# One round of units in four with samples on partitions, its sums made by ScalarE

## The chip, the cores and the metric

One core of a Trainium2 chip runs the whole program in one launch. The metric is the device time of an execution in microseconds (us); the median of three is 481.1 us (480.73 to 481.41). The program owns the five engines: TensorE (PE; PEld is its weight load), VectorE (DVE), ScalarE (ACT), GpSimd (POOL) and SyncE (SP), which issues bulk DMAs. Each engine works through its own list in order; semaphores tie the lists together.

## The reference

For 1024 samples, 32 embedding rows of 64 numbers are gathered, one from each table. For every pair (i, j) of features, i < j, there is a 64x64 matrix K_p, and the network reads the number x_i K_p x_j. With the 32 plain sums and 16 dense numbers these 496 products go through a three-layer perceptron.

```python
e = stack([tbl_f[ids[:, f]] for f in range(32)], axis=1)       # (1024, 32, 64)
z = sum(e, -1)                                                # (1024, 32)
outer = einsum('bpd,pde,bpe->bp', e[:, II], kernels, e[:, JJ]) # (1024, 496)
h = concatenate([z, outer, dense_ctx], axis=1)
h = maximum(h @ W_top1 + b_top1, 0)    # 544 -> 512
h = maximum(h @ W_top2 + b_top2, 0)    # 512 -> 256
y = h @ W_top3                         # 256 -> 1
```

All data is fp32.

## The kernel before

**Tiling.** The samples go in 4 blocks of 256 (`W`), and the features in 16 pairs (2m, 2m+1). A *pair* step takes the gathered rows of a feature pair (`x_nat`, samples on partitions), transposes them on PE (L430) into `xt_ps`, and ACT copies that into `x2` (L342), where the 2x64 numbers of the pair lie on partitions and the samples along the free dimension. DVE sums the same gathered rows over their 64 numbers (L385).

**Units.** A unit (a, m) stands for the four products of features 2a, 2a+1 with 2m, 2m+1 (m = None: two products inside pairs a and a+1). Two units make one step of the plan, called *unit* s there; in this text u0 to u63 are these steps of a block. For each, PE multiplies K by `x2` into one of three slots of `t_ps` (L450 on the upper, L452 on the lower 64 rows, side by side), so that a column is a sample and a row an (e of feature j). DVE multiplies the 128x1024 result by `x2` of the other features (L404, L400 for m = None) into a slot of `prod`. What is left is a sum over 64 partitions. Two steps are a *round* (round r is u2r and u2r+1), and PE sums a round by 4 multiplications (in 8 passes) with a 0/1 matrix into `z_ps` (L468, `sum_round`). Sixteen rounds (a *generation*, two in a block) fill `z_ps`, and ACT copies it to `z_sb` (L360).

**Order.** One list, `plan`, is written by a loop with assumed costs (a unit step 0.95, a round of sums 1.0, a pair 0.4, one pair every 5.0 us), and every engine goes through it in that order. A batch of sums is put in as soon as `units - 3 >= 2 * (rounds of the batch and before)`: three unit steps after its last one. Batches have 4, 3, 3, 3 and 3 rounds in a generation. POOL gathers a pair by four indirect DMAs (L315) into one of 8 slots. `x_other` copies on ACT (L350) serve the steps with m = None (u3, u15, u35, u63 of a block) and are put in at most three steps ahead.

**Waits that matter here.** PE may issue step s when the product of step s-3 is done (three `t_ps` slots); DVE needs a free slot of `prod` (16); a pair's transposes need the copy of the pair before, since `xt_ps` is one buffer; a generation's first sums need the copy of `z_ps`.

**End.** After the last unit step PE runs layer 1 for the first half of the samples (from L504), then the last three rounds of sums, then the rest of the perceptron.

Of the kernel before, what the change touches and what calls it, by code (L numbers as in the profile page):

```python
# [6 lines left out]
F = 32  # L7
# [43 lines left out]
Z_TILES = GENS * SUB + 1  # L51
LAST_Z = Z_TILES - 1
K_CHUNK = 8
K_CHUNKS = UNITS // K_CHUNK
# [23 lines left out]


def runs(ms):  # L80
# [12 lines left out]
def build(nc, ids, tables, kmat, dense_t, w1, b1, w2, b2, w3, out):  # L93
    fp32, i32 = mybir.dt.float32, mybir.dt.int32
    ALU = mybir.AluOpType
    RELU = mybir.ActivationFunctionType.Relu

    T_SLOTS = 3
    P_SLOTS = 16
    X_SLOTS = 16 // CHUNKS  # L100
    X_BLOCKS = 2
# [4 lines left out]
    K_AHEAD = 2  # L106
    SUM_BATCHES = [4, 3, 3, 3, 3]
    assert sum(SUM_BATCHES) == ROUNDS_A_Z

    with ExitStack() as ctx:  # L110
# [21 lines left out]
        w3_sb = sb("w3_sb", [PART, N2])  # L132
        y_sb = sb("y_sb", [1, B])

        h1_sb = k_sb[:, 0:N1 * B].rearrange("p (n b) -> p n b", b=B)
        h2_sb = k_sb[:, N1 * B:(N1 + N2) * B].rearrange("p (n b) -> p n b", b=B)

        t_ps = ctx.enter_context(nc.psum_tensor("t_ps", [PART, T_SLOTS, 2 * HB], fp32))
# [14 lines left out]
        s_prod = sem("prod_ready")  # L153
        s_sum = sem("sum_rounds_done")
        s_xsum = sem("embedding_sums_done")
        s_xsumt = sem("embedding_sums_transposed")
# [9 lines left out]
        ALL_S = BLOCKS * S  # L166
        ALL_ROUNDS = BLOCKS * ROUNDS
        ALL_INNER = [s for s in range(ALL_S) if SUPERS[s % S][0][1] is None]
# [13 lines left out]
        plan = []  # L182
        now, units, rounds, pairs, others, batches, due, summed = 0.0, 0, 0, 0, 0, 0, 0, 0
        while units < ALL_S:
            if pairs < PAIRS and now >= FIRST + EVERY * (pairs + 1) and units >= (pairs // NF - 1) * S:
                plan.append(("pair", pairs))
                pairs += 1
                now += PAIR
                due += pairs % NF == 0
            elif pairs_needed(units) <= pairs:  # L190
                while others < len(ALL_INNER) and ALL_INNER[others] <= units + OTHER_LEAD and \
                        pairs_needed(ALL_INNER[others]) <= pairs + 1:
                    plan.append(("other", ALL_INNER[others]))
                    others += 1
                plan.append(("unit", units))
                units += 1
                now += UNIT
                if units - SUM_LAG >= A_ROUND * (rounds + SUM_BATCHES[batches % len(SUM_BATCHES)]):
                    for _ in range(SUM_BATCHES[batches % len(SUM_BATCHES)]):
                        plan.append(("sum", rounds))  # L200
                        rounds += 1
                        now += ROUND
                    batches += 1
# [8 lines left out]
        while rounds < ALL_ROUNDS:  # L212
            plan.append(("sum", rounds))
            rounds += 1

# [3 lines left out]
        for what, n in plan:  # L219
            if what == "sum" and n % ROUNDS_A_Z == ROUNDS_A_Z - 1:  # L220
                z_order.append((n // ROUNDS, n % ROUNDS // ROUNDS_A_Z))
            elif what == "embedding sums":
                z_order.append((n, None))
# [43 lines left out]
        def _(sp):  # L267
# [9 lines left out]
            sp.wait_ge(s_const, 5)  # L277
            for row in (DENSE_ROW, D + DENSE_ROW):
# [19 lines left out]
        def _(pool):  # L298
# [3 lines left out]
            for n in range(PAIRS):  # L302
                b, m = pair_m(n)
                slot = n % X_SLOTS
                if n % NF == 0 and b < 2:
                    pool.wait_ge(s_ids[b], 16)
                if n >= X_SLOTS:

                    pool.wait_ge(s_xt, n - X_SLOTS + 1)
                    pool.wait_ge(s_xsum, n - X_SLOTS + 1)  # L310
                for r in range(2):
                    f = 2 * m + r
                    for c in range(CHUNKS):
                        at = (b * CHUNKS + c) * F + f
                        nc.gpsimd.indirect_dma_start(  # L315
                            x_nat[:, slot, c, D * r:D * r + D], None, tables[f],
                            bass.IndirectOffsetOnAxis(ap=ids_all[:, at:at + 1], axis=0),
                        ).then_inc(s_gather[slot], 16)

        @block.scalar  # L320
        def _(act):
# [13 lines left out]
            for what, n in plan:  # L335
# [16 lines left out]
                elif what == "embedding sums":  # L352
                    act.wait_ge(s_const, 5)
# [3 lines left out]
                elif what == "sum" and n % ROUNDS_A_Z == ROUNDS_A_Z - 1:  # L357
                    b, gen = n // ROUNDS, n % ROUNDS // ROUNDS_A_Z
                    act.wait_ge(s_sum, n + 1)
                    nc.scalar.copy(z_sb[:, gen * SUB:gen * SUB + SUB, block_cols(b)],  # L360
# [9 lines left out]
        def _(dve):  # L370
# [4 lines left out]
            nc.vector.memset(select[D:PART, SEL0 + 1:SEL0 + 2], 1.0).then_inc(s_const, 1)  # L375
            nc.vector.memset(z_sb[:, LAST_Z, :], 0.0).then_inc(s_const, 1)
            for what, s in plan:
                if what == "pair":
                    b, m = pair_m(s)
                    slot = s % X_SLOTS  # L380
                    if b > 1:
# [3 lines left out]
                    nc.vector.tensor_reduce(x_sums[:, b % 2, :, 2 * m:2 * m + 2],  # L385
                                            x_nat[:, slot, :, :].rearrange("p c (f d) -> p c f d", d=D),
                                            mybir.AxisListType.X, ALU.add).then_inc(s_xsum, 1)
# [31 lines left out]
        def _(pe):  # L419
            def pair(n, blocks_summed):  # L420
# [8 lines left out]
                for c in range(CHUNKS):  # L429
                    last = nc.tensor.transpose(xt_ps[:, c * PART:c * PART + PART], x_nat[:, slot, c, :], ident[:, :])  # L430
                last.then_inc(s_xt, 1)

            def unit(s):
                b, units = s // S, SUPERS[s % S]
                if b == 0:
                    for c in range(K_CHUNKS):
                        if s * SUB <= c * K_CHUNK < s * SUB + SUB:
# [21 lines left out]
            def sum_round(g):  # L459
                k = g % ROUNDS_A_Z  # L460
                pe.wait_ge(s_prod, A_ROUND * (g + 1))
                if k == 0 and g > 0:

                    before = g // ROUNDS_A_Z - 1
                    pe.wait_ge(s_zout, z_done(before // GENS, before % GENS))
                for c in range(2 * A_ROUND):
                    s = A_ROUND * g + c // 2
                    last = nc.tensor.matmul(z_ps[ROWS * c:ROWS * c + ROWS, :], selector(k),  # L468
                                            prod[:, s % P_SLOTS, c % 2 * HB:c % 2 * HB + HB],
                                            start=(k == 0), stop=(k == ROUNDS_A_Z - 1))  # L470
                last.then_inc(s_sum, 1)

            def embedding_sums(b, pairs_done):
# [65 lines left out]

            pe.wait_ge(s_const, 4)  # L540
            pe.wait_ge(s_ident, 1)
            pairs_done, blocks_summed = 0, 0
            for what, n in plan:
# [5 lines left out]
                elif what == "sum":  # L549
                    sum_round(n)  # L550
                elif what == "embedding sums":
                    embedding_sums(n, pairs_done)
# [60 lines left out]
```

## Time and profile before

| What | Value |
|---|---|
| Median of 3 runs | 481.1 us |
| The profiled execution's own time | 480.71 us |
| Its span in the profile | 478.9 us |
| PE busy | 443.6 us (93%) |
| DVE busy | 322.4 us (67%) |
| ACT busy | 46.4 us (10%) |
| POOL busy | 242.3 us (51%) |
| Granted TensorE clock | 0.996 of full speed |

A busy time is the union of an engine's instructions; matmul ends are modelled, and an engine that is filled by waiting for slots can still look busy. A group of the page has the line, engine, operation, tiles and count, then busy us and mean ns of one, then the idle time in front and its releaser. In a timeline the first number is the start and the second the length, consecutive instructions of one line merged ("x6").

### The profile page before, as it was taken

The page shows a single profiled execution, that of the slowest core. Times are in us where ns is not written, and L with a number is a line of the kernel's source. Part 1 is how long each engine was busy: PE and PEld are TensorE (multiplying, and loading weights), DVE is VectorE, ACT ScalarE, POOL GpSimd, SP SyncE. Part 2 cuts the span into 40 slices and gives each one's busy share as a digit, 9 for nine tenths or more (in the row PEclk, how much of TensorE's full clock was granted, in tenths as well). Part 3 has the DMA queues.
Part 4 walks back from the last instruction along what each step waited for, and adds up shares of the span by engine and source line. Part 5 has one row for each costly group of instructions (what it writes and reads, how often), then busy time and mean ns, then how long its engine had stood idle before and what let it go on. Part 6 is the DMA issues. An engine that isn't in the chain of part 4 may idle for free.

```text
span 478.9 us, 8131 instructions
## 1 busy us (share of the span) xinstructions
PE 443.6 (93%) x3328; PEld 255.9 (53%) x3328; DVE 322.4 (67%) x332; ACT 46.4 (10%) x104; POOL 242.3 (51%) x261
## 2 busy tenths in 40 slices
PE   0278999999999999999999999999999999999997
PEld 0154665646665556555656555665566556543432
DVE  1155888867887778787878878788768777831011
ACT  1101001110111011001111010010100000001101
POOL 6777777777777777777777777770000000000000
PEclk9998999999999999999999999999999999999999
DMA  4444453112223111111111111110000000000000
GB/s 159 115 126 146 117 156 85 27 28 51 70 49 92 29 28 27 29 26 29 27 27 29 26 29 27 27 29 2 1 0 1 1 1 1 2 0 0 1 0 0
DMA packets 12198, 19.42 MB, mean 41 GB/s; under 512 B 5089, under 2 KB 5217, under 8 KB 12162
## 3 DMA queue, kind: packets, MB, share of 16 engines
q0 software_dynamic: 8192, 8.40, 8.9%
q1 hardware_dynamic: 3682, 10.36, 6.7%
q8 instruction: 27, 0.44, 0.4%
q10 hardware_dynamic: 288, 0.13, 0.2%
q14 instruction: 9, 0.07, 0.1%
HBM read 18.88 MB, written 0.00 MB: 39 GB/s over the span
## 4 chain that ended last, share of the span: by engine, by line
PE 45%; POOL 39%; issue 13%; DMA 2%; DVE 0%; POOLq 0%
POOL x_nat L315 39%; PE t_ps L450 21%; PE z_ps L468 11%; PE t_ps L511 4%; PE t_ps L524 3%; PE t_ps L452 2%; PE xt_ps L511 2%; DMA x_nat<-in_tbl,ids_all 2%; PE xt_ps L430 1%; PE z_ps L511 1%; PE t_ps L504 0%; PE t_ps L535 0%; PE xt_ps L504 0%; DMA ids_all<-in_ids 0%; DVE k_sb L415 0%
## 5 line engine op out<-in xcount | busy, mean ns | idle before, releaser
L404 DVE TENSOR_TENSOR prod<-t_ps,x 128x1024 f32<-128x1024 f32 x240 | 278.6, 1215 | 73.3 <-PE t_ps L452 73.3
L315 POOL DMA_INDIRECT x_nat<-in_tbl,ids_all x256 | 241.8, 945 | 78.9 <-issue 76.8
L450 PE MATMUL t_ps<-x,k_sb 64*128 64x256 f32 x1024 | 254.7, 391 | 3.7 <-ACT x L342 1.9
L452 PE MATMUL t_ps<-x,k_sb 64*128 64x256 f32 x960 | 242.2, 394 | 0.0
L450 PEld LDWEIGHTS t_ps<-x,k_sb 64*128 64x128 f32 x1024 | 182.3, 189 | 57.7 <-issue 38.3
L452 PEld LDWEIGHTS t_ps<-x,k_sb 64*128 64x128 f32 x960 | 170.8, 189 | 0.0
L468 PE MATMUL z_ps<-prod,select 128*32 128x512 f32 x1024 | 118.2, 596 | 0.0
L468 PEld LDWEIGHTS z_ps<-prod,select 128*32 128x32 f32 x1024 | 29.2, 109 | 66.3 <-issue 45.7
L430 PE MATMUL xt_ps<-ident,x_nat 128*128 128x128 f32 x128 | 28.9, 309 | 27.3 <-DMA x_nat<-in_tbl,ids_all 23.7
L342 ACT COPY x<-xt_ps 128x256 f32<-128x256 f32 x64 | 23.8, 373 | 248.8 <-PE xt_ps L430 248.8
L430 PEld LDWEIGHTS xt_ps<-ident,x_nat 128*128 128x128 f32 x128 | 13.2, 145 | 61.9 <-DMA x_nat<-in_tbl,ids_all 31.9
L385 DVE TENSOR_REDUCE x_sums<-x_nat 128x4 f32<-128x256 f32 x64 | 26.2, 410 | 21.5 <-DMA x_nat<-in_tbl,ids_all 21.5
L415 DVE TENSOR_SCALAR k_sb<-t_ps,b_sb 128x512 f32<-128x512 f32 x5 | 3.8, 751 | 37.1 <-PE t_ps L511 20.8
L400 DVE TENSOR_TENSOR prod<-t_ps,x 128x1024 f32<-128x1024 f32 x16 | 19.5, 1219 | 12.2 <-PE t_ps L452 12.2
L511 PE MATMUL t_ps<-z_sb,w_sb 128*128 128x512 f32 x40 | 18.0, 597 | 0.0
L452 PE MATMUL t_ps<-x_other,k_sb 64*128 64x256 f32 x64 | 17.4, 392 | 0.0
L524 PE MATMUL t_ps<-k_sb,w_sb 128*128 128x512 f32 x32 | 14.2, 598 | 0.9 <-issue 0.9
L511 PEld LDWEIGHTS t_ps<-z_sb,w_sb 128*128 128x128 f32 x40 | 7.4, 190 | 10.1 <-issue 10.1
L360 ACT COPY z_sb<-z_ps 128x512 f32<-128x512 f32 x8 | 4.7, 585 | 80.8 <-PE z_ps L468 80.8
L452 PEld LDWEIGHTS t_ps<-x_other,k_sb 64*128 64x128 f32 x64 | 11.2, 187 | 0.0
L524 PEld LDWEIGHTS t_ps<-k_sb,w_sb 128*128 128x128 f32 x32 | 5.9, 190 | 9.2 <-issue 9.2
L350 ACT COPY x_other<-x 64x512 f32<-64x512 f32 x16 | 9.8, 616 | 0.3
(32 smaller groups left out, 41.8 us busy)
## 6 DMA issues: line engine op xcount, KB each, us to landing
k_sb<-in_kmat SPq DMA_DIRECT2D x16, 512.0 KB, 3.3
x_nat<-in_tbl,ids_all POOLq DMA_INDIRECT x256
w_sb<-in_w SPq DMA_DIRECT2D x4, 256.0 KB
w_sb<-in_w SPq DMA_DIRECT2D x1, 512.0 KB
w_sb<-in_w SPq DMA_DIRECT2D x2, 128.0 KB
z_sb<-in_dense_t SPq DMA_DIRECT2D x2, 64.0 KB, 4.1
ids_all<-in_ids ACTq DMA_DIRECT2D x1, 96.0 KB, 3.6
ids_all<-in_ids ACTq DMA_DIRECT2D x1, 32.0 KB, 1.7
```

The costliest lines, as they stand in the source:

```text
L315: nc.gpsimd.indirect_dma_start(x_nat[:, slot, c, D * r:D * r + D], None, tables[f], bass.IndirectOffsetOnAxis(ap=ids_all[:, at:at + 1], ax ...
L342: nc.scalar.copy(x2_of(b)[:, m, :], xt_ps[:, 0:W]).then_inc(s_x2, 1)
L350: nc.scalar.copy(x_other[D:PART, k % O_SLOTS, :, :], x2_of(b)[0:D, a + 1:a + 2 * SUB:2, :])\
L385: nc.vector.tensor_reduce(x_sums[:, b % 2, :, 2 * m:2 * m + 2], x_nat[:, slot, :, :].rearrange("p c (f d) -> p c f d", d=D), mybir.AxisLis ...
L400: nc.vector.tensor_tensor(dst, src, xj, ALU.mult).then_inc(s_prod, 1)
L404: last = nc.vector.tensor_tensor(dst[:, :, at:at + n, :], src[:, :, at:at + n, :], xj, ALU.mult)
L430: last = nc.tensor.transpose(xt_ps[:, c * PART:c * PART + PART], x_nat[:, slot, c, :], ident[:, :])
L450: nc.tensor.matmul(t_ps[:, s % T_SLOTS, j * W:j * W + W], k_sb[0:D, at], x2_of(b)[0:D, a, :], start=True, stop=True)
L452: last = nc.tensor.matmul(t_ps[:, s % T_SLOTS, HB + j * W:HB + j * W + W], k_sb[D:PART, at], second, start=True, stop=True)
L468: last = nc.tensor.matmul(z_ps[ROWS * c:ROWS * c + ROWS, :], selector(k), prod[:, s % P_SLOTS, c % 2 * HB:c % 2 * HB + HB], start=(k == 0) ...
L511: last = nc.tensor.matmul(bank(q + r), w1_sb[:, zt, (n + r) * PART:(n + r) * PART + PART], z_sb[:, zt, cols(h)], start=False, stop=(gen == ...
L524: last = nc.tensor.matmul(bank(q), w2_sb[:, k, n * PART:n * PART + PART], h1_sb[:, k, cols(h)], start=(k == 0), stop=(k == N1 - 1))
```

## The change

Eight of the 32 rounds of a block (`NAT_ROUNDS`: 3, 6, 9, 11, 18, 21, 25, 28) are computed the other way round. In such a round each of its two steps takes one chunk of 128 samples and all four units of the round: `x2` is now the stationary operand and K the moving one (2 multiplications of 64x128 with 512 columns), so that samples lie on partitions of `t_ps`. DVE multiplies it by the gathered rows in `x_nat` into one of two slots of `prod_nat`. The sum over 64 numbers is then along the free dimension, and ACT makes it: 16 copies of 64 elements for each step, each with an accumulated output of one column in `z_nat` ("reduce"). At the end of a generation PE adds `z_nat` into `z_ps` by 4 multiplications with the identity ("nat sums").

The other rounds keep their sums on PE, in batches of 3 of such rounds (4 batches in a generation), with 8 instead of 16 slots of `prod`. `x_nat` now holds two whole blocks; POOL waits, before the first gather of blocks 2 and 3, for all products of the block two before. The first steps are unchanged but for one more memset on DVE, for which PE waits too.

```diff
+NAT_ROUNDS = [3, 6, 9, 11, 18, 21, 25, 28]
...
-    P_SLOTS = 16
-    X_SLOTS = 16 // CHUNKS
+    P_SLOTS = 8
+    NAT_SLOTS = 2
+    X_SLOTS = 8
...
-    SUM_BATCHES = [4, 3, 3, 3, 3]
+    NAT_LAG = 2
+    A_BATCH = 3
...
-        x_nat = sb("x_nat", [PART, X_SLOTS, CHUNKS, 2 * D])
+        x_nat = sb("x_nat", [PART, X_BLOCKS, CHUNKS, F * D])
+        prod_nat = sb("prod_nat", [PART, NAT_SLOTS, 2 * HB])
+        z_nat = sb("z_nat", [PART, 2, CHUNKS, SUB, PART])
...
+        T_ROUNDS = [g for g in range(BLOCKS * ROUNDS) if g % ROUNDS not in NAT_ROUNDS]
+        BATCHES = []
+        for gen in range(ALL_GENS):
+            here = [g for g in T_ROUNDS if g // ROUNDS_A_Z == gen]
+            BATCHES += [here[k:k + A_BATCH] for k in range(0, len(here), A_BATCH)]
...
+        def sum_batch():
+            nonlocal now, batches
+            for g in BATCHES[batches]:
+                plan.append(("sum", g))
+                now += ROUND
+            gen = BATCHES[batches][-1] // ROUNDS_A_Z
+            batches += 1
+            if batches == len(BATCHES) or BATCHES[batches][0] // ROUNDS_A_Z > gen:
+                plan.append(("nat sums", gen))
+
         while units < ALL_S:
+            while reduced < len(NAT_SUPERS) and NAT_SUPERS[reduced] + NAT_LAG < units:
+                plan.append(("reduce", NAT_SUPERS[reduced]))
+                reduced += 1
...
-                if units - SUM_LAG >= A_ROUND * (rounds + SUM_BATCHES[batches % len(SUM_BATCHES)]):
...
+                if batches < len(BATCHES) and units - SUM_LAG >= A_ROUND * (BATCHES[batches][-1] + 1):
+                    sum_batch()
...
+                if n % NF == 0 and b >= X_BLOCKS:
+
+                    pool.wait_ge(s_prod, (b - X_BLOCKS + 1) * S)
...
+                elif what == "reduce":
+                    rnd, c = n // A_ROUND, n % A_ROUND
+                    gen, q = rnd // ROUNDS_A_Z, NAT_SUPERS.index(n)
+                    act.wait_ge(s_prod, n + 1)
+                    if gen >= 2:
+
+                        act.wait_ge(s_zps, gen - 1)
+                    for r in range(2):
+                        for k in range(2 * A_ROUND):
+                            for e in range(2):
+                                at = r * HB + k * PART + e * D
+                                row = ROWS * (2 * (k // SUB) + r) + 2 * (rnd % ROUNDS_A_Z) + e
+                                part = prod_nat[:, q % NAT_SLOTS, at:at + D]
+                                last = nc.scalar.activation(part, part, COPY,
+                                                            accum_out=z_nat[:, gen % 2, c, k % SUB, row:row + 1])
+                    last.then_inc(s_nat, 1)
...
+            nc.vector.memset(z_nat[:, :, :, :, :], 0.0).then_inc(s_const, 1)
...
-                if s >= P_SLOTS:
-
-                    dve.wait_ge(s_sum, (s - P_SLOTS) // A_ROUND + 1)
                 dve.wait_ge(s_t, s + 1)
-                dst = prod[:, s % P_SLOTS, :].rearrange("p (r j b) -> p r j b", r=2, b=W)
+                if s in NAT_SUPERS:
+                    q = NAT_SUPERS.index(s)
+                    if q >= NAT_SLOTS:
+
+                        dve.wait_ge(s_nat, q - NAT_SLOTS + 1)
+                    at = PART * round_units(s // A_ROUND % ROUNDS)[0][1]
+                    view = lambda t: t.rearrange("p (r e) -> p r e", r=2)
+                    xj = x_nat[:, b % X_BLOCKS, s % A_ROUND, at:at + HB].unsqueeze(1).broadcast_to([PART, 2, HB])
+                    nc.vector.tensor_tensor(view(prod_nat[:, q % NAT_SLOTS, :]), view(t_ps[:, s % T_SLOTS, :]), xj,
+                                            ALU.mult).then_inc(s_prod, 1)
+                    continue
+                q = T_SUPERS.index(s)
+                if q >= P_SLOTS:
+
+                    dve.wait_ge(s_sum, (q - P_SLOTS) // A_ROUND + 1)
...
+                if s in NAT_SUPERS:
+                    a = units[0][0]
+                    samples = slice(s % A_ROUND * PART, s % A_ROUND * PART + PART)
+                    k = s % S // A_ROUND * A_ROUND * SUB
+                    for r in range(2):
+                        rows = slice(D * r, D * r + D)
+                        last = nc.tensor.matmul(t_ps[:, s % T_SLOTS, HB * r:HB * r + HB], x2_of(b)[rows, a, samples],
+                                                k_sb[rows, k * PART:k * PART + HB], start=True, stop=True)
+                    last.then_inc(s_t, 1)
+                    return
...
+            def nat_sums(gen):
+
+                pe.wait_ge(s_nat, len([s for s in NAT_SUPERS if s // A_ROUND // ROUNDS_A_Z <= gen]))
+                for c in range(CHUNKS):
+                    for j in range(SUB):
+                        at = j * W + c * PART
+                        last = nc.tensor.matmul(z_ps[:, at:at + PART], z_nat[:, gen % 2, c, j, :], ident[:, :],
+                                                start=False, stop=True, skip_group_check=True)
+                last.then_inc(s_zps, 1)
```

## Rows read from the trace of the kernel before

**Rows 1.** The page: busy time by engine, and the shares of the chain.
```profile
PE 443.6 (93%) x3328; PEld 255.9 (53%) x3328; DVE 322.4 (67%) x332; ACT 46.4 (10%) x104; POOL 242.3 (51%) x261
...
PE 45%; POOL 39%; issue 13%; DMA 2%; DVE 0%; POOLq 0%
```

**Rows 2.** Timeline of VectorE alone, 340 to 425 us: start, length, what [idle before].
```profile
366.87 6.88 DVE L404 TENSOR_TENSOR prod<-t_ps,x 128x1024 f32<-128x1024 f32 x6 [1.78 <-PE t_ps L452]
...
384.19 1.23 DVE L400 TENSOR_TENSOR prod<-t_ps,x 128x1024 f32<-128x1024 f32 x1 [1.78 <-PE t_ps L452]
385.33 8.00 DVE L404 TENSOR_TENSOR prod<-t_ps,x 128x1024 f32<-128x1024 f32 x7
395.97 6.88 DVE L404 TENSOR_TENSOR prod<-t_ps,x 128x1024 f32<-128x1024 f32 x6 [2.64 <-PE t_ps L452]
```

**Rows 3.** Timeline of 362 to 375 us: matmuls of TensorE.
```profile
366.37 0.38 PE L450 MATMUL t_ps<-x,k_sb 64*128 64x256 f32 x1
...
366.59 0.38 PE L450 MATMUL t_ps<-x,k_sb 64*128 64x256 f32 x1
...
369.37 0.45 PE L450 MATMUL t_ps<-x,k_sb 64*128 64x256 f32 x1
...
370.50 0.45 PE L450 MATMUL t_ps<-x,k_sb 64*128 64x256 f32 x1
...
371.57 2.78 PE L468 MATMUL z_ps<-prod,select 128*32 128x512 f32 x24
374.28 0.48 PE L450 MATMUL t_ps<-x,k_sb 64*128 64x256 f32 x1
```

**Rows 4.** The page: groups of instructions.
```profile
L404 DVE TENSOR_TENSOR prod<-t_ps,x 128x1024 f32<-128x1024 f32 x240 | 278.6, 1215 | 73.3 <-PE t_ps L452 73.3
...
L342 ACT COPY x<-xt_ps 128x256 f32<-128x256 f32 x64 | 23.8, 373 | 248.8 <-PE xt_ps L430 248.8
...
L400 DVE TENSOR_TENSOR prod<-t_ps,x 128x1024 f32<-128x1024 f32 x16 | 19.5, 1219 | 12.2 <-PE t_ps L452 12.2
...
L511 PEld LDWEIGHTS t_ps<-z_sb,w_sb 128*128 128x128 f32 x40 | 7.4, 190 | 10.1 <-issue 10.1
...
L360 ACT COPY z_sb<-z_ps 128x512 f32<-128x512 f32 x8 | 4.7, 585 | 80.8 <-PE z_ps L468 80.8
...
L350 ACT COPY x_other<-x 64x512 f32<-64x512 f32 x16 | 9.8, 616 | 0.3
```

**Rows 5.** Timeline of VectorE, 130 to 230 us: a pair's sums between products.
```profile
131.61 0.41 DVE L385 TENSOR_REDUCE x_sums<-x_nat 128x4 f32<-128x256 f32 x1
131.94 2.35 DVE L404 TENSOR_TENSOR prod<-t_ps,x 128x1024 f32<-128x1024 f32 x2
```

**Rows 6.** Timeline of 96 to 104 us: a block's sums and a pair on TensorE.
```profile
96.70 0.39 PE L477 MATMUL xt_ps<-ident,x_sums 128*32 128x128 f32 x2
...
100.02 0.38 PE L450 MATMUL t_ps<-x,k_sb 64*128 64x256 f32 x1
...
100.33 0.44 PE L430 MATMUL xt_ps<-ident,x_nat 128*128 128x128 f32 x2
...
100.70 0.48 PE L450 MATMUL t_ps<-x,k_sb 64*128 64x256 f32 x1
```

**Rows 7.** Timeline of 38 to 49 us.
```profile
39.05 0.44 PE L430 MATMUL xt_ps<-ident,x_nat 128*128 128x128 f32 x2 [0.54 <-DMA x_nat<-in_tbl,ids_all]
...
46.35 0.44 PE L430 MATMUL xt_ps<-ident,x_nat 128*128 128x128 f32 x2
```

**Rows 8.** Timeline of 416 to 430 us: the start of layer 1.
```profile
423.40 0.59 PE L504 MATMUL xt_ps<-z_sb,w_sb 64*128 64x512 f32 x1
...
424.35 3.70 PE L511 MATMUL xt_ps<-z_sb,w_sb 128*128 128x512 f32 x8
```

**Rows 9.** Timeline of ScalarE, 334 to 339 us.
```profile
337.45 1.13 ACT L350 COPY x_other<-x 64x512 f32<-64x512 f32 x2
```

**Rows 10.** Line 315 alone: duration min/median/max, first and last start.
```profile
L315 POOL DMA_INDIRECT x_nat<-in_tbl,ids_all x256: 940/944/1093, 2.7 to 321.3; - x128
```

More of the change, by code:

```diff
@@ L77, in z_row, with round_units @@
     return rnd // ROUNDS_A_Z * SUB + j, ROWS * c + 2 * (rnd % ROUNDS_A_Z)
+def round_units(rnd):
+    return SUPERS[A_ROUND * rnd] + SUPERS[A_ROUND * rnd + 1]
+for _rnd in NAT_ROUNDS:
+    _units = round_units(_rnd)
+    assert all(unit == (_units[0][0], _units[0][1] + k) for k, unit in enumerate(_units))
 def runs(ms):
@@ L154, in build @@
         s_sum = sem("sum_rounds_done")
+        s_nat = sem("nat_sums_done")
+        s_zps = sem("z_ps_complete")
         s_xsum = sem("embedding_sums_done")
@@ L166, in build @@
         ALL_S = BLOCKS * S
-        ALL_ROUNDS = BLOCKS * ROUNDS
+        ALL_GENS = BLOCKS * GENS
+        T_ROUNDS = [g for g in range(BLOCKS * ROUNDS) if g % ROUNDS not in NAT_ROUNDS]
[3 more added lines that the diff above has]
+            BATCHES += [here[k:k + A_BATCH] for k in range(0, len(here), A_BATCH)]
+        T_SUPERS = [s for s in range(BLOCKS * S) if s // A_ROUND % ROUNDS not in NAT_ROUNDS]
+        NAT_SUPERS = [s for s in range(BLOCKS * S) if s // A_ROUND % ROUNDS in NAT_ROUNDS]
         ALL_INNER = [s for s in range(ALL_S) if SUPERS[s % S][0][1] is None]
@@ L182, in build @@
         plan = []
-        now, units, rounds, pairs, others, batches, due, summed = 0.0, 0, 0, 0, 0, 0, 0, 0
+        now, units, pairs, others, batches, due, summed, reduced = 0.0, 0, 0, 0, 0, 0, 0, 0
+        def sum_batch():
[7 more added lines that the diff above has]
+                plan.append(("nat sums", gen))
         while units < ALL_S:
+            while reduced < len(NAT_SUPERS) and NAT_SUPERS[reduced] + NAT_LAG < units:
+                plan.append(("reduce", NAT_SUPERS[reduced]))
+                reduced += 1
             if pairs < PAIRS and now >= FIRST + EVERY * (pairs + 1) and units >= (pairs // NF - 1) * S:
@@ L197, in build @@
                 now += UNIT
-                if units - SUM_LAG >= A_ROUND * (rounds + SUM_BATCHES[batches % len(SUM_BATCHES)]):
[L199 to L203, printed above, removed]
+                if batches < len(BATCHES) and units - SUM_LAG >= A_ROUND * (BATCHES[batches][-1] + 1):
+                    sum_batch()
                     if summed < due:
@@ L211, in build @@
         plan.append(("layer 1", 0))
-        while rounds < ALL_ROUNDS:
-            plan.append(("sum", rounds))
-            rounds += 1
+        while batches < len(BATCHES):
+            sum_batch()
+        assert reduced == len(NAT_SUPERS) and summed == BLOCKS
         z_order = []
         for what, n in plan:
-            if what == "sum" and n % ROUNDS_A_Z == ROUNDS_A_Z - 1:
-                z_order.append((n // ROUNDS, n % ROUNDS // ROUNDS_A_Z))
+            if what == "nat sums":
+                z_order.append((n // GENS, n % GENS))
             elif what == "embedding sums":
@@ L315, in _ @@
                         nc.gpsimd.indirect_dma_start(
-                            x_nat[:, slot, c, D * r:D * r + D], None, tables[f],
+                            x_nat[:, b % X_BLOCKS, c, D * f:D * f + D], None, tables[f],
                             bass.IndirectOffsetOnAxis(ap=ids_all[:, at:at + 1], axis=0),
@@ L356, in _ @@
                     nc.scalar.copy(z_sb[D:D + F, LAST_Z, block_cols(n)], xt_ps[0:F, 0:W]).then_inc(s_zout, 1)
-                elif what == "sum" and n % ROUNDS_A_Z == ROUNDS_A_Z - 1:
-                    b, gen = n // ROUNDS, n % ROUNDS // ROUNDS_A_Z
-                    act.wait_ge(s_sum, n + 1)
+                elif what == "reduce":
[13 more added lines that the diff above has]
+                    last.then_inc(s_nat, 1)
+                elif what == "nat sums":
+                    b, gen = n // GENS, n % GENS
+                    act.wait_ge(s_zps, n + 1)
                     nc.scalar.copy(z_sb[:, gen * SUB:gen * SUB + SUB, block_cols(b)],
@@ L385, in _ @@
                     nc.vector.tensor_reduce(x_sums[:, b % 2, :, 2 * m:2 * m + 2],
-                                            x_nat[:, slot, :, :].rearrange("p c (f d) -> p c f d", d=D),
+                                            x_nat[:, b % X_BLOCKS, :, 2 * D * m:2 * D * m + 2 * D]
+                                            .rearrange("p c (f d) -> p c f d", d=D),
                                             mybir.AxisListType.X, ALU.add).then_inc(s_xsum, 1)
@@ L429, in pair @@
                 for c in range(CHUNKS):
-                    last = nc.tensor.transpose(xt_ps[:, c * PART:c * PART + PART], x_nat[:, slot, c, :], ident[:, :])
+                    last = nc.tensor.transpose(xt_ps[:, c * PART:c * PART + PART],
+                                               x_nat[:, b % X_BLOCKS, c, 2 * D * m:2 * D * m + 2 * D], ident[:, :])
                 last.then_inc(s_xt, 1)
@@ L460, in sum_round @@
                 k = g % ROUNDS_A_Z
+                opens = T_ROUNDS.index(g) == 0 or T_ROUNDS[T_ROUNDS.index(g) - 1] // ROUNDS_A_Z < g // ROUNDS_A_Z
                 pe.wait_ge(s_prod, A_ROUND * (g + 1))
-                if k == 0 and g > 0:
+                if opens and g >= ROUNDS_A_Z:
                     before = g // ROUNDS_A_Z - 1
@@ L466, in sum_round @@
                 for c in range(2 * A_ROUND):
-                    s = A_ROUND * g + c // 2
+                    q = T_SUPERS.index(A_ROUND * g + c // 2)
                     last = nc.tensor.matmul(z_ps[ROWS * c:ROWS * c + ROWS, :], selector(k),
-                                            prod[:, s % P_SLOTS, c % 2 * HB:c % 2 * HB + HB],
-                                            start=(k == 0), stop=(k == ROUNDS_A_Z - 1))
+                                            prod[:, q % P_SLOTS, c % 2 * HB:c % 2 * HB + HB],
+                                            start=opens, stop=False, skip_group_check=True)
                 last.then_inc(s_sum, 1)
+            def nat_sums(gen):
[6 more added lines that the diff above has]
+                last.then_inc(s_zps, 1)
             def embedding_sums(b, pairs_done):
@@ L550, in _ @@
                     sum_round(n)
+                elif what == "nat sums":
+                    nat_sums(n)
                 elif what == "embedding sums":
```

14 lines of the change are left out of this document (7 added, 7 removed).

## The prediction

> **What bounds the kernel now.** I read the page first: PE is busy 93% and makes 45% of the chain, POOL 39% [rows 1]. That looks like a kernel bound by PE, with gathers behind it, and a change that takes sums off PE would then pay in full. So I looked next at a stretch without gathers and copies, in VectorE's timeline [rows 2]. There DVE multiplies six steps in 6.88 us and is idle for 1.78: a cycle of 8.66 us for six steps and three rounds of sums. Back to back a product takes (6.88 - 1.215) / 5 = 1.133 us.
>
> PE's timeline of the same cycle says who waits [rows 3]. Its four column groups of a step start 0.215 apart, so a step costs 0.86 when nothing holds it; but the last two steps start 369.37 and 370.50, which is 1.13 apart. They wait for a slot of `t_ps`, that is for DVE. PE calls this busy. Then come the sums (371.57 to 374.28), in which DVE runs out of work. So neither engine is the bound alone: a cycle is DVE's pace for all steps, plus a gap of 8.66 - 6 x 1.133 = 1.86 us for each batch of sums. A longer cycle shows it: 384.19 to 395.97 is 11.78 us for eight steps and four rounds, and 8 x 1.133 + 1.86 + 0.86 (the fourth round; I use 0.87 = 2.61 / 3) is 11.79.
>
> With pairs, each adds either 0.33 on DVE (131.61 to 131.94, [rows 5]) or 0.47 on PE (100.70 - 100.33 + about 0.1 of start, [rows 6]); I take 0.37. A block's embedding sums cost about 0.5 (0.39 and a start, [rows 6]). The check: from the transposes of pair 7 (46.35, [rows 7]) to layer 1 (423.40, [rows 8]) there are 245 steps, 38 batches of which 7 have a fourth round, 56 pairs and 4 embedding sums: 277.6 + 70.7 + 6.1 + 20.7 + 2.0 = 377.1. The trace has 377.05. The gathers are thus close behind, but not the bound in this stretch.
>
> **The change part by part.**
>
> *Sums leave PE.* A generation has 12 rounds summed on PE instead of 16, in 4 batches instead of 5. A round removed gives back 0.87 only if PE sets the pace; by the cycle above DVE's products remain, and what goes is one gap of 1.86 and one fourth round of 0.87, 2.7 us a generation. With 8 slots of `prod`, the third step behind a batch may have to wait for that batch's first round, which ends about when DVE gets there; the gap behind it (1.78 idle) hides it, and without cover it would cost some 0.2 a batch.
>
> *The new steps.* On PE they have the same columns as the old ones, and 0.86 lies under DVE's 1.133 in a long cycle, so I cost a difference at nothing; the cover is 0.27 a step. DVE's product has the same shape. Its nearest rows, with and without a broadcast operand, are 1215 and 1219 ns [rows 4], so 64 of them differ by 0.3 us either way.
>
> *Nat sums.* Four products of 128x128 with 128 columns, in 8 passes. A pass of 512 columns takes about 0.44 (3.54 for 8, the start of the next group being 427.89 less 424.35, [rows 8]), so 128 columns take 0.11: 0.9 us is the low end. If each pass also waits for its weight load (0.19, [rows 4]) it is 2.4. I take 1.4, nearer the low end since loads mostly overlap. Seven lie ahead of layer 1 (9.8; 6 to 17), one behind it.
>
> *Start.* Pair 7 now comes after 10 steps and 3 rounds instead of 11 and 4: 46.35 - 0.86 - 0.87 = 44.6. The extra memset ends microseconds before the first product and is hidden by the first gathers.
>
> *Sum without ScalarE.* From 44.6: 246 steps 278.7, 30 batches 55.8, 7 nat sums 9.8, 56 pairs 20.7, embedding sums 2.0, together 367.0; layer 1 starts at 411.6 instead of 423.4, and 1.4 is added behind it. Net -10.4 us.
>
> *ScalarE's new work.* This decides the sign. ACT has 10% of work now [rows 1]; it gets 64 reductions of 16 accumulating copies. No row shows such a copy. Of 512 elements from PSUM it takes 585 ns, of 256 it takes 373 [rows 4], so an element costs 0.83 and 64 cost 53 ns. Two copies within SBUF take 1.13 together, one alone 0.616 [rows 4, 9]; they start 0.514 apart, so a copy holds the engine for 0.09 beyond its elements: 0.143 for one of 64. If the accumulated sum comes at no cost, a reduction takes T = 16 x 0.143 = 2.3 us. It cannot cost less, since each copy is an instruction. If each copy and the write of its sum are two instructions that don't overlap, each with the whole fixed part of 0.19 (0.616 - 0.424), T = 16 x 0.437 = 7.0. I take a second instruction at the overlapped fixed part: 16 x (0.143 + 0.09) = 3.73, because the only back-to-back pair of SBUF copies in the trace overlaps.
>
> The Trainium skill speaks against the change here: "VectorE: DVE Perf Modes", section on the TRN2 errata, gives a ScalarE instruction within SBUF 224 cycles besides its elements at 1.2 GHz and advises operands of at least 512 elements. A single L350 agrees (736 cycles are 613 ns, the row has 616), but the next one starts 0.1 before that. By the rule without overlap an estimate is 16 x 0.24 = 3.84 for the copies alone and 6.8 with a read of each sum; that would be the second rival below.
>
> *Where ACT is late.* On average T = 3.73 fits: 64 x 3.73 + 46 = 285 us. But products of new rounds have two slots, and rounds 9 and 11 stand two apart. I count from the end of u12's product (round 6). DVE: u13 to u18 with one pair's sums end at 7.1; the gap and a pair make 2.33; u19 (round 9's second) ends at 10.6, and u23 (round 11's second) is due at 14.3. ACT: u12's reduction, a copy of a pair (0.37), u13's; then the next pair's copy, which cannot come before PE's batch of sums (about 8.6); then u18's, a copy, u19's, done at 9.1 + 2T. u23 needs that slot, so it is late by 2T - 5.2: 2.3 us. DVE waits in order, u24 and u25 fill `t_ps`, and PE stops. DVE is the pace in this cycle, so nothing gives it back.
>
> The second place: the `x_other` copy for u63 now stands behind the reductions of u56 and u57. From the end of u56's product it is through at 2T + 1.0, and 1.1 later u63's product can begin; DVE would be there at about 9.4 (two steps, the gap, a pair, four steps, a pair's sums). Late by 2T - 7.3: 0.1 us. Together 4T - 12.5 a block, 2.4 us, four times 9.7. Other waits behind ACT (a pair's copy behind u23's reduction, ahead of the embedding sums) I put at below 1 us.
>
> *POOL.* Its new waits come at gathers 128 and 192, issued from 2.7 with 1.25 between them [rows 10]: 163 and 243 us. By the same terms block 0's products end at 44.6 + 61.2 (54 steps) + 11.2 (6 batches) + 10.6 (nat sums, 17 pairs, embedding sums, waits) = 128, and a block takes 72.5 + 14.9 + 12.0 = 99 us, so block 1's end at 227. The waits cost nothing now; the cover is some 16 us.
>
> *Result.* -10.4 + 9.7 = -0.7: 480.71 - 0.7 = 480.0 us. The profiled execution is 0.4 below the median of 481.1, so against the runs shown this is about 0.2% faster, which is about what a measurement of this kernel can tell from no change.
>
> **The rivals.**
>
> 1. *ScalarE keeps up.* If T is 2.9 or less, u23 waits at most 0.6 and u63 not at all: 480.7 - 10.4 + at most 2.4, 470 to 473, most likely 471. For it: ACT's copies overlap [rows 9]. Against it: a sum in another place than the copy needs a write of its own. Chance 0.13.
>
> 2. *ScalarE becomes the bound* (slower). The place is u23's wait for u19's reduction, the price 4T - 12.5 a block, and it decides from T = 3.78, where 4 x 2.6 eats the 10.4. From T = 4.1 on u13's reduction ends too late for u18's as well. At 4.5, u23 waits 3.8 + 1.2 and u63 1.7: 27 in all, 497 us. At 5.3 it is about 11 + 3.4 a block, 528. At 7.0 ACT alone has 64 x 7.0 + 46 = 494 us of work, and the end is near 575. For it: no row shows the sum's price, and the single copy's 0.616. Against it: the overlap. Chance 0.22, most of it near 4.5.
>
> 3. *PE is the bound after all*, and all its work counts: 32 x 0.87 - 8 x 1.4 = 16.6, so 464. For it stands 93% busy; against it the two steps 1.13 apart and the sum of 377.1. Chance 0.03.
>
> 4. *The gathers bind*: a wait of POOL for block 1's products at gather 192. It needs block 1 to end 16 us later than worked out, so it comes only with the second rival or with a slow start; 482 to 490, say 486. Chance 0.05.
>
> **How the numbers follow.** The forecast (T of 3.5 to 4.0) has 0.57: 4T - 12.5 is 1.5 to 3.5 a block, 476.3 to 484.3, most likely 480.0. Over that, nat sums at their ends move it by -4 and +8. Time 480.0; range 468 to 500: below lie the third rival, above the second beyond 4.6, together under 0.2. Faster by over 0.2% (under 480.1): about half of 0.57, with 0.13 and 0.03: 0.45. Within: 0.15. Slower: the rest of the forecast's 0.57, with 0.22 and 0.05: 0.40.
>
> **What would show it.** DVE's products still 1.13 apart, in runs of 10, 10, 6, 6 and 8 steps between idle gaps of about 1.8. On ACT 1024 accumulating copies in groups of 16, a group taking 3.7 us. One wait of about 2 us a block of DVE's new product for ACT, at u23, and almost none elsewhere. PE's sums in 96 rounds. If ACT's groups take under 3 us, or over 4, the forecast's step for T is wrong; if DVE has no wait for ACT and the time is still near 480, the gap of a batch or the nat sums are.

## The result

The changed kernel takes 497.94 us (median of 4, 495.96 to 498.83) against 480.96 before: a ratio of 1.0349, 95% interval 1.0334 to 1.0363, so 17 us slower. The forecast was 480.0. The profiled execution took 495.96 us with a span of 494.2, which is 15.3 longer than before.

The page after: busy times, the granted clock in 40 slices, the chain's shares, and the new groups.

```profile
PE 434.5 (88%) x2880; PEld 238.0 (48%) x2880; DVE 324.5 (66%) x333; ACT 289.8 (59%) x2152; POOL 242.5 (49%) x261
...
PEclk9998888999999999999999899999997999989999
...
PE 59%; ACT 22%; issue 7%; POOL 5%; DVE 5%; DMA 1%; DVEq 0%; ACTq 0%; POOLq 0%
...
L407 ACT ACTIVATE prod_nat<-prod_nat 128x64 f32<-128x64 f32 x1024 | 245.0, 243 | 21.4 <-DVE prod_nat L455 21.2
...
L407 ACT ACTIVATION_READ_ACCUMULATOR prod_nat<-prod_nat 128x1 f32 x1024 | 193.5, 189 | 0.0
...
L455 DVE TENSOR_TENSOR prod_nat<-t_ps,x_nat 128x1024 f32<-128x1024 f32 x64 | 76.9, 1218 | 38.0 <-PE t_ps L516 26.2
```

Against [rows 1], ACT went from 46.4 to 289.8 us and now has 22% of the chain, where it had none. DVE is where it was, and its new product takes 1218 ns, as the old ones do [rows 4]. PE lost 9 us of busy time and the kernel still got longer. In the clock line seven of the 40 slices are at 0.8 or 0.7; the kernel before has one, at 36 to 48 us (its clock is 0.996 over the span, this one's 0.972).

ScalarE's timeline after shows what one accumulating copy is: two instructions, and from the first copy of a reduction to the first of the next 212.22 - 208.38 = 3.84 us.

```profile
208.38 0.26 ACT L407 ACTIVATE prod_nat<-prod_nat 128x64 f32<-128x64 f32 x1
208.54 0.19 ACT L407 ACTIVATION_READ_ACCUMULATOR prod_nat<-prod_nat 128x1 f32 x1
208.63 0.24 ACT L407 ACTIVATE prod_nat<-prod_nat 128x64 f32<-128x64 f32 x1
...
212.22 0.24 ACT L407 ACTIVATE prod_nat<-prod_nat 128x64 f32<-128x64 f32 x1
```

So T is 3.84, where 3.73 was taken; the forecast's formula gives 4T - 12.5 = 2.9 a block, 11.4 in all: 1 us slower than before, not 17. Nor is the second rival's point (4.5 for 497 us) reached. T was right, and the time still came out as if it were 4.5.

### The profile page after: what moved, and what is told of

Read it like the earlier page. It is cut to its first block, busy times and chain, and to the rows that moved or that the text cites. A ratio compares the mean times of both kernels' runs of the same rounds, so it can differ in the third digit from the quotient of the medians.

```text
span 494.2 us, 9339 instructions
## 1 busy us (share of the span) xinstructions
PE 434.5 (88%) x2880; PEld 238.0 (48%) x2880; DVE 324.5 (66%) x333; ACT 289.8 (59%) x2152; POOL 242.5 (49%) x261
## 4 chain that ended last, share of the span: by engine, by line
PE 59%; ACT 22%; issue 7%; POOL 5%; DVE 5%; DMA 1%; DVEq 0%; ACTq 0%; POOLq 0%
PE t_ps L528 22%; ACT prod_nat L407 20%; PE z_ps L547 14%; PE t_ps L516 6%; POOL x_nat L352 5%; PE t_ps L600 4%; PE xt_ps L497 3%; PE t_ps L613 3%; DVE prod L471 2%; DVE prod_nat L455 2%; PE z_ps L558 2%; PE t_ps L530 2%; PE xt_ps L600 2%; PE z_ps L600 1%; ACT x L379 1%
## 5 line engine op out<-in xcount | busy, mean ns | idle before, releaser
L407 ACT ACTIVATE prod_nat<-prod_nat 128x64 f32<-128x64 f32 x1024 | 245.0, 243 | 21.4 <-DVE prod_nat L455 21.2
L471 DVE TENSOR_TENSOR prod<-t_ps,x 128x1024 f32<-128x1024 f32 x176 | 206.7, 1217 | 38.6 <-PE t_ps L530 33.9
L528 PE MATMUL t_ps<-x,k_sb 64*128 64x256 f32 x768 | 202.7, 404 | 26.2 <-ACT x_other L387 9.2
L407 ACT ACTIVATION_READ_ACCUMULATOR prod_nat<-prod_nat 128x1 f32 x1024 | 193.5, 189 | 0.0
L530 PE MATMUL t_ps<-x,k_sb 64*128 64x256 f32 x704 | 186.7, 405 | 0.0
L528 PEld LDWEIGHTS t_ps<-x,k_sb 64*128 64x128 f32 x768 | 142.9, 196 | 76.1 <-issue 61.4
L530 PEld LDWEIGHTS t_ps<-x,k_sb 64*128 64x128 f32 x704 | 131.0, 196 | 0.0
L455 DVE TENSOR_TENSOR prod_nat<-t_ps,x_nat 128x1024 f32<-128x1024 f32 x64 | 76.9, 1218 | 38.0 <-PE t_ps L516 26.2
L547 PE MATMUL z_ps<-prod,select 128*32 128x512 f32 x768 | 90.0, 602 | 0.0
L516 PE MATMUL t_ps<-k_sb,x 64*128 64x512 f32 x256 | 68.4, 626 | 1.7 <-DVE prod L471 0.9
L379 ACT COPY x<-xt_ps 128x256 f32<-128x256 f32 x64 | 23.3, 364 | 76.7 <-PE xt_ps L497 74.5
L547 PEld LDWEIGHTS z_ps<-prod,select 128*32 128x32 f32 x768 | 21.8, 111 | 57.0 <-issue 35.8
L467 DVE TENSOR_TENSOR prod<-t_ps,x 128x1024 f32<-128x1024 f32 x16 | 19.6, 1222 | 25.1 <-PE t_ps L530 25.0
L516 PEld LDWEIGHTS t_ps<-k_sb,x 64*128 64x128 f32 x256 | 22.3, 187 | 22.3 <-issue 20.3
```

Of the source, the lines that this page charges most:

```text
L379: nc.scalar.copy(x2_of(b)[:, m, :], xt_ps[:, 0:W]).then_inc(s_x2, 1)
L407: last = nc.scalar.activation(part, part, COPY, accum_out=z_nat[:, gen % 2, c, k % SUB, row:row + 1])
L455: nc.vector.tensor_tensor(view(prod_nat[:, q % NAT_SLOTS, :]), view(t_ps[:, s % T_SLOTS, :]), xj, ALU.mult).then_inc(s_prod, 1)
L471: last = nc.vector.tensor_tensor(dst[:, :, at:at + n, :], src[:, :, at:at + n, :], xj, ALU.mult)
L516: last = nc.tensor.matmul(t_ps[:, s % T_SLOTS, HB * r:HB * r + HB], x2_of(b)[rows, a, samples], k_sb[rows, k * PART:k * PART + HB], start= ...
L528: nc.tensor.matmul(t_ps[:, s % T_SLOTS, j * W:j * W + W], k_sb[0:D, at], x2_of(b)[0:D, a, :], start=True, stop=True)
```

## The experiments

Times are medians; the kernel before ran beside each (480.9 to 481.2). "Step" is a unit step. Where two kernels are compared place by place, the numbers come from their profiled executions, whose times can lie some us off the medians (the changed kernel's 495.96 is the fastest of its four). The diffs show the lines that matter, with ... for the rest.

**How much is ScalarE's at all?** Two doses of its work.

```diff
                             for e in range(2):
+                                if not (r == 0 and k == 0 and e == 0):    # the second kernel: if not (e == 0)
+                                    continue
...
```

> Each reduction makes one accumulating copy instead of 16 (the other 15 sums are left out); everything else is as changed. Theory (VectorE's waits for slots and copies behind the reductions, and the lower granted clock that follows them, are all of the loss): the gain of 10.4 us that was worked out without ScalarE appears, 468 to 473 us, with a granted clock of 0.99 again. Rival (the new steps, the 8 slots of prod or the nat sums cost what was lost): 480 us or more.

> Each reduction makes 8 of its 16 accumulating copies (half of the new rounds' sums left out), so it takes about 1.92 us instead of 3.84. Theory (waits begin at a threshold: 2T - 5.2 for the second step of round 11 and 2T - 7.3 for u63 are both below zero): within 3 us of the kernel with one copy, 469 to 474. Rival (the loss goes with the amount of work on ScalarE): half way between that and the changed kernel, about 484.

Measured: 463.77 us (ratio 0.9649, 0.9633 to 0.9665) and 464.19 (0.9654, 0.9638 to 0.9670). Both lie 4 to 5 us below their ranges, since the gain without ScalarE's work had been worked out too small; the two differ by 0.4, and both rivals are wrong. Half of ScalarE's work costs nothing that these runs can tell, and the whole of it 34 us: the loss does not go with the amount. The other parts of the change are not where it lies; with them and a sixteenth of the copies the kernel gains 17.1 us, more than the 10.4 worked out. The chains of the two kernels put times to it: the nat sums that end each generation, after and then with one copy.

```profile
91.30 1.09 PE z_ps L558 x8
...
142.94 1.09 PE z_ps L558 x8
...
295.45 1.09 PE z_ps L558 x8
```

```profile
80.36 1.09 PE z_ps L560 x8
...
128.75 1.09 PE z_ps L560 x8
...
272.47 1.09 PE z_ps L560 x8
```

From such rows, the 34.1 us between the two spans are lost in these places: 10.9 up to the end of block 0's first generation, then 3.3, 3.3, 1.6, 3.9, 2.2 and 5.3 in the next six, 2.4 up to layer 1, 1.2 behind it. The forecast had 2.3 in each first generation and 0.1 in each second.

**Block 0.** Its first ten-odd pairs are needed as soon as they are copied. Here is TensorE's timeline after at u16 (55.70) and around u24, and ScalarE's.

```profile
55.70 0.45 PE L528 MATMUL t_ps<-x,k_sb 64*128 64x256 f32 x1 [2.73 <-issue]
...
66.00 0.44 PE L497 MATMUL xt_ps<-ident,x_nat 128*128 128x128 f32 x2
66.36 1.99 PE L516 MATMUL t_ps<-k_sb,x 64*128 64x512 f32 x8
71.68 0.76 PE L528 MATMUL t_ps<-x,k_sb 64*128 64x256 f32 x1 [3.33 <-ACT x L379]
...
72.24 0.63 PE L528 MATMUL t_ps<-x,k_sb 64*128 64x256 f32 x1
```

```profile
55.26 0.35 ACT L379 COPY x<-xt_ps 128x256 f32<-128x256 f32 x1
...
71.14 0.18 ACT L407 ACTIVATION_READ_ACCUMULATOR prod_nat<-prod_nat 128x1 f32 x1
71.23 0.35 ACT L379 COPY x<-xt_ps 128x256 f32<-128x256 f32 x1
```

The second of these pairs is transposed by 66.4 and copied at 71.2, behind two reductions; TensorE stands still for 3.33 us, and when it goes on, a multiplication that takes 0.38 at full clock [rows 3] takes 0.63. At u16 it is the same: the copy at 55.26 comes behind a reduction, and TensorE starts 0.09 us after the end of it, having stood for 2.73 us (the row names no releaser; u16 needs that pair). Leaving block 0 out was the test:

```diff
-        T_ROUNDS = [g for g in range(BLOCKS * ROUNDS) if g % ROUNDS not in NAT_ROUNDS]
+        T_ROUNDS = [g for g in range(BLOCKS * ROUNDS) if g < ROUNDS or g % ROUNDS not in NAT_ROUNDS]
...
```

> Block 0 keeps all its sums on TensorE (in batches of 3); blocks 1 to 3 as changed. Theory (block 0 loses most, because its units wait for pairs just copied, and those copies stand behind reductions; its sums end 8 us later than before the change): 488 to 490 us. Rival (each block loses alike, 15 us over four blocks): about 492 us.

Measured: 492.62 us (1.0262, 1.0227 to 1.0296), the rival's number. Both numbers had been counted from the profiled execution's 496, so the rival meant a gain of 4 us and the theory one of 6 to 8; the medians differ by 5.3 and the spans by 5.8. By itself this settles nothing. All of the gain lies in block 0's first generation, which ends 6.0 us earlier; its second generation takes 51.6 us with all sums on TensorE, as it did with the new rounds. Behind it, block 1's first generation took 53.9 us instead of 50.2, with a stretch at half clock (168 to 180 us) that had not been there, and its second gave back 2.3.

**The two rounds two apart.**

```diff
-NAT_ROUNDS = [3, 6, 9, 11, 18, 21, 25, 28]
+NAT_ROUNDS = [2, 6, 9, 13, 18, 21, 25, 28]
```

> The new rounds are 2, 6, 9, 13, 18, 21, 25, 28, so that they stand 3 or 4 apart in every generation and the batches have 8 steps each; the same number of reductions. Theory (the wait of 2.4 us a block at round 11 is made by the two rounds two apart, and the clock falls behind it in blocks 2 and 3 with it): 482 to 486 us. Rival (ScalarE's amount of work is what counts): 496 us as the changed kernel.

Measured: 488.76 us (1.0179, 1.0145 to 1.0213), 3 above the range. The first generations of blocks 1 to 3 take 47.6, 48.9 and 46.0 us, within 0.8 of the kernel with one copy, so that wait is all but gone (VectorE waits 1.9 us in all for a slot, not 11.8); what is left stands in block 0's first generation (+11.5) and in what follows the first generations (+4.9, +1.6, +3.9, and +1.9 from block 3's first to the last nat sums).

**The copy for u63.**

```diff
-    OTHER_LEAD = 3
+    OTHER_LEAD = 8
```

> As changed, but x_other copies may stand up to 8 steps ahead in the plan instead of 3, so that the copy for u63 comes before the reductions of u56 and u57. Theory (TensorE waits 2.3 to 2.9 us a block for that copy just before a batch of sums, where its own lateness is the kernel's): 486 to 489 us, the second generation of each block about 2 us shorter, the first as it was. Rival (the prediction's price: VectorE is only 0.1 to 0.7 us late there): 494 to 496.

Measured: 487.44 us (1.0110, 1.0060 to 1.0161). TensorE's four waits for that copy, seen here in the waits of the changed kernel, are gone, and 10.5 us with them by the medians. The theory's range holds. This kernel's runs spread over 6.7 us, so the place is the better measure: the stretches behind the first generations, where the copy is needed, became 2.1, 1.1, 2.2 and 3.6 us shorter, the last with a fall of the clock gone as well.

```profile
PE t_ps L528 <- ACT x_other L387: 9.2, 4, 2.9
...
DVE prod_nat L455 <- ACT prod_nat L407: 11.8, 7, 2.6
...
PE t_ps L528 <- ACT x L379: 4.4, 3, 3.3
```

**A third slot** for the new products takes the second of these lines away instead.

```diff
-    NAT_SLOTS = 2
+    NAT_SLOTS = 3
```

> As changed, with three slots of prod_nat instead of two, so that u23's product needs the reduction of u18 and not of u19. Theory (VectorE's waits for ScalarE's slots, 2.4 us and the falls of the clock behind them, go in blocks 1 to 3; copies behind reductions stay): 482 to 487 us, no wait of VectorE for ScalarE over 0.3 us. Rival (ScalarE falls back further and its copies come later by what VectorE gained): 493 us or more.

Measured: 489.89 us (1.0197, 1.0170 to 1.0224), between the two. No wait of VectorE for a slot is left, the x_other waits are the same 9.2 us, and 8 us are gained. Not all of that is the slot's: of the 8.7 us between the profiled executions, 3.9 lie in block 0's first generation, where TensorE waits 2.73 and 3.33 us as before and only the clock does not fall behind these waits.

**The clock.** In windows of 4 us after the change, the granted clock (third number from the end, of full speed) falls behind idle stretches of PE (its busy time is the second number): 0.67 us busy in 68 to 72, then 0.50, the lower of its two levels (1.2 instead of 2.4 GHz).

```profile
64.00:68.00 4.00, 4.00 (x28) 2.24 (x24) 3.61 (x4) 4.00 (x35) 3.08 (x4) 1.00 0.53 162
68.00:72.00 4.00, 0.67 (x4) 0.35 (x4) 1.90 (x3) 4.00 (x34) 3.08 (x4) 0.82 0.52 157
72.00:76.00 4.00, 4.00 (x18) 2.71 (x16) 2.37 (x3) 4.00 (x35) 3.08 (x4) 0.50 0.37 112
...
276.00:280.00 4.00, 2.44 (x15) 2.01 (x17) 3.81 (x5) 4.00 (x35) 2.99 (x4) 0.85 0.13 25
280.00:284.00 4.00, 4.00 (x28) 2.12 (x28) 2.76 (x3) 3.97 (x33) 2.88 (x4) 0.72 0.14 29
```

To price it, TensorE was given more to do in front of those waits:

```diff
+            def repeat(s):
+                return 3 if s % S in ((15, 23, 62) if s < S else (25, 62)) else 1
...
-                    for r in range(2):
+                    for r in [0, 1] * repeat(s):
...
-                for j, (a, m) in enumerate(units):
+                for j, (a, m) in list(enumerate(units)) * repeat(s):
```

> As changed, but TensorE computes five kinds of steps three times over (u15, u23 and u62 of block 0, u25 and u62 of the others), 1.7 us more work each, in front of the places where it waits 2 to 3 us for ScalarE; the result is unchanged. Theory (the idle stretches make the granted clock fall, and the stretches at half clock that follow cost time of their own): no stretch at half clock after 50 us, and 489 to 493 us in spite of the added work. Rival (those stretches lie under other engines' waits): 496 us or more.

Measured: 487.17 us (1.0128, 1.0111 to 1.0145), 2 below the range. The clock stays up, as the view by core has it:

```profile
core 0: 485.4 us, clock 1.000
```

With 1.7 us of useless work at each of nine places the kernel is 10.8 us faster, and VectorE still waits the same 11.8 us for slots. Between the profiled executions it is 8.8, and the places speak for the clock: 4.0 in block 0's first generation, 0.9 and 2.2 in those of blocks 2 and 3 and 1.6 behind, all stretches in which the clock had fallen; the other four generations, in which it had not, agree within 0.1. So the falls cost about 9 to 11 us. Its runs also agree to 0.3 us (486.99 to 487.25), while the changed kernel's spread over 2.9.

**Smaller reductions, so that no copy waits long.** Each reduction goes into the plan in four parts as ScalarE's time (0.96 a part) allows, and at the latest before the step that needs its slot.

```diff
+        def reduce_parts(upto, paced):
+            nonlocal reduced, act_free
+            while reduced < upto and (not paced or act_free <= now):
+                plan.append(("reduce", reduced))
+                reduced += 1
+                act_free = max(act_free, now) + PART_TIME
...
```

> As changed with the same rounds and the same number of copies, but each reduction is put into the plan in four parts of four copies, at the pace at which ScalarE gets through them (0.96 us a part), so that a pair's copy or an x_other copy stands behind one part at most. Theory (copies queued behind whole reductions cost some 9 us in block 0 and 2 us in the second half of each block; the wait for a slot at round 11 stays with about 3 us a block): 473 to 479 us. Rival (the amount of ScalarE's work, or of semaphore traffic, costs the time): 490 us or more.

> Both: rounds 2, 6, 9, 13, 18, 21, 25, 28 and reductions in four paced parts. All 1024 accumulating copies stay. Theory (with both waits gone, ScalarE's work is hidden): 464 to 469 us, granted clock 0.99. Rival: 478 us or more.

Measured: 507.12 us (1.0549, 1.0508 to 1.0589) and 494.34 (1.0293, 1.0240 to 1.0345): both theories are wrong, and each kernel is slower than the one that it was to repair. The rivals' numbers came, but not because of the amount of ScalarE's work, as the last kernels below show. The waits of the first show why.

```profile
DVE prod_nat L469 <- ACT prod_nat L420: 45.9, 20, 6.7
```

ScalarE goes through its list in order. A part put behind a pair's copy waits until TensorE has come to that pair's transposes, so reductions now came late: ScalarE's own waits for transposes went from 74.5 to 99.7 us, and VectorE waited 45.9 us for slots instead of 11.8. This order trades one wait for another.

**The repairs together.** The spaced rounds and the early x_other copies (first kernel below); with them no new rounds in block 0's first generation (second); with a third slot as well (third).

```diff
-        T_ROUNDS = [g for g in range(BLOCKS * ROUNDS) if g % ROUNDS not in NAT_ROUNDS]
+        T_ROUNDS = [g for g in range(BLOCKS * ROUNDS) if g < ROUNDS_A_Z or g % ROUNDS not in NAT_ROUNDS]
...
```

> Spaced rounds and early x_other copies, block 0 as changed (new rounds from the start). Theory (what is left is block 0's first generation, whose steps wait for pairs copied behind reductions, some 10 us): 477 to 481 us, so about as before the change. Rival (the two repairs overlap): 486 us.

> The three repairs that the runs point to, together: new rounds spaced 3 or 4 apart, x_other copies up to 8 steps ahead, and no new rounds in the first generation of block 0 (28 instead of 32 on ScalarE). Theory (these three waits and the clock falls behind them are what ScalarE's work cost): 467 to 473 us, granted clock 0.99. Rival (ScalarE's work costs time wherever it stands): 480 us or more.

> The three repairs with three slots of prod_nat as well. Theory (with spaced rounds no product waits for a slot any more): the same as with two slots, within 1.5 us, 467 to 473. Rival (slots still set the pace somewhere): faster by 3 us or more.

Measured: 480.21 us (0.9985, 0.9953 to 1.0017), 469.15 (0.9749, 0.9732 to 0.9765) and 467.58 (0.9727, 0.9708 to 0.9746). All three lie in their theories' ranges. The third is 1.57 us faster than the second, but not by its slot: 1.6 us lie in block 0's first generation, which has no new rounds in either, and every later generation agrees within 0.01 us. The second kernel's page:

```profile
PE 429.7 (92%) x2944; PEld 234.7 (50%) x2944; DVE 322.7 (69%) x333; ACT 260.1 (56%) x1896; POOL 242.3 (52%) x261
```

ScalarE still makes 896 of the 1024 sums, and the kernel is 5.4 us from the one that makes almost none. Between the profiled executions it is 7.3: 4.9 lie in block 0's first generation (its end at 85.31 against 80.36), where this kernel has no new rounds and all sums on TensorE, and 2.3 in all that follows. So the work itself is nearly hidden, and it was where it stood that cost time. The last two kernels are 2.5% and 2.7% faster than the kernel before.

## Why the prediction was wrong

- *Sum without ScalarE*: -10.4 was worked out, -17.1 measured. The cycle (1.13 a step, one gap a batch) held. In these rows of VectorE after the change eight steps and a batch take 419.69 - 408.84 = 10.85, and the terms give 8 x 1.133 + 1.86 = 10.92.

```profile
408.84 1.23 DVE L455 TENSOR_TENSOR prod_nat<-t_ps,x_nat 128x1024 f32<-128x1024 f32 x1 [1.70 <-PE t_ps L516]
409.98 6.87 DVE L471 TENSOR_TENSOR prod<-t_ps,x 128x1024 f32<-128x1024 f32 x6
416.77 1.22 DVE L455 TENSOR_TENSOR prod_nat<-t_ps,x_nat 128x1024 f32<-128x1024 f32 x1
419.69 1.23 DVE L455 TENSOR_TENSOR prod_nat<-t_ps,x_nat 128x1024 f32<-128x1024 f32 x1 [1.70 <-PE t_ps L516]
```

  The start held too: with one copy, pair 7 is transposed at 44.76, for 44.6. A whole generation was priced too high: one between the ends of block 0's and block 3's first takes 47.5 us (365.32 - 80.36, over 6), where the terms give 48.3. Nat sums (1.09, not 1.4) are 0.3 of that. The rest lies in the gaps rather than in the pairs, since the generation with only four pairs is further off (319.53 to 365.32 is 45.8, the terms give 47.1).
- *ScalarE's new work*: right. T is 3.84, two instructions that overlap. By the table in "VectorE: DVE Perf Modes" of the Trainium skill, section on the TRN2 errata, an estimate without overlap is 6.8. The rows above start 0.16 and 0.09 apart although they last 0.24 and 0.19, so the measurement decides for the overlap.
- *Where ACT is late, u23*: right in place and size; VectorE's timeline after has it at 2.4, 2.4 and 2.6 us in blocks 1 to 3, here block 2 (with 2.1 in block 0, these are 9.5 of its 11.8 us of waits for slots). The clock that fell behind two of the three was not in the price.

```profile
272.55 1.21 DVE L455 TENSOR_TENSOR prod_nat<-t_ps,x_nat 128x1024 f32<-128x1024 f32 x1
276.19 1.23 DVE L455 TENSOR_TENSOR prod_nat<-t_ps,x_nat 128x1024 f32<-128x1024 f32 x1 [2.43 <-ACT prod_nat L407]
```

- *Where ACT is late, u63*: the step failed in size. VectorE was there when it was worked out to be (9.3 us behind u56's product in blocks 0 to 2, 8.6 in block 3, for 9.4), but then waited 1.98, 0.72, 2.05 and 1.46 us, where 0.1 stood (0.4 with T = 3.84). In blocks 0 and 2 ScalarE was not free when u56's product ended, as the forecast had it: it still made the last reduction of round 25 and a pair's copy, and began u56's reduction 1.3 and 1.4 us late. VectorE's rows of block 2 show u57's product waiting for the slot that this reduction of round 25 frees, and then u63's for TensorE, which had waited 2.91 us for the copy. Issued early, the copy gave back 2.1, 1.1 and 2.2 us in blocks 0 to 2, a little more than VectorE's waits.

```profile
329.42 1.22 DVE L455 TENSOR_TENSOR prod_nat<-t_ps,x_nat 128x1024 f32<-128x1024 f32 x1 [1.01 <-ACT prod_nat L407]
...
339.44 1.23 DVE L467 TENSOR_TENSOR prod<-t_ps,x 128x1024 f32<-128x1024 f32 x1 [2.05 <-PE t_ps L530]
```

- *"Other waits behind ACT ... below 1 us"*: the step that failed most. A pair's copy was followed only where pairs run a block ahead. In block 0 the next steps need it at once: 10.9 us by the end of its first generation, where 2.3 stood. Of these, TensorE's waits of 2.73 and 3.33 us for two copies and the 4.0 that the clock cost there come to 10.1. The kernels with and without new rounds there differ by 11.1 us (480.21 and 469.15), between the profiled executions by 9.3, of which 7.6 lie in that generation.
- *TensorE's clock* had no step at all. [rows 3] were read at full clock and taken to hold through new waits. It cost 8.8 us between the profiled executions (10.8 by the medians), and lies inside the places above: of TensorE's eight waits of 2.0 to 3.3 us that ScalarE made, five were followed by steps at half clock, and so cost more than their own length.
- Rival 2 had the sign, and its 497 was nearly the number, but by luck: it needed T = 4.5, and with 3.84 its price makes 1 us. That the kernel without ScalarE's work gains 17.1, near the 16.6 of rival 3, is chance too: if TensorE were the bound, eight steps and a batch would take 8 x 0.86 + 2.61 = 9.5 us, and they take 10.85.

Not tried: the pairs' copies on an engine other than ScalarE, and block 0 with the clock held up and the copies in front.

## What to carry over

Work given to an idle engine is hidden only if every other item in that engine's list can wait as long as the new item takes: go through the list and ask, for each, who waits for it and what is due next there, at the start of the program as well as in the steady part. Follow that list over more than one piece of new work: what was left over from the round before made the next reduction start late. And a wait can cost more than its length, when the clock falls behind it. Moving work to places with room can be worth more than making less of it: even spacing, one copy issued earlier and nothing new in the start turned 3.5% slower into 2.5% faster, with 896 of the 1024 sums kept.

## What was not expected of the hardware

Waits of TensorE of 2.0 to 3.3 us were often followed by a stretch at half clock, though not always, and the length does not tell which. After u23's stop it waited 2.48 us in block 1 and the clock stayed up; it waited 2.15 and 2.68 in blocks 2 and 3 and the clock fell (0.85 and 0.72; 0.72 and 0.50 in windows of 4 us). Of the waits for u63's copy, that of 2.91 us in block 2 was not followed by a fall, that of 2.05 in block 3 was. The runs of one kernel also agree less where its clock fell: those of the kernel with the early x_other copies differ by 6.7 us with clocks of 0.965 to 0.986, those of the one without new rounds in the first generation by 0.15 us, all at 0.996.
